# Query-half tiles of four batch entries in a fused attention and expert kernel: six position-term units instead of eight

## Chip, cores and metric

The kernel runs on all 8 cores of one Trainium2 chip. Each core takes 8 of the 64 batch entries (64 queries and 64 keys each, width 128) and works alone; no data passes between cores. The metric is the device time in microseconds of the slowest core, the median of several executions.

## The reference, cut to what matters

```python
# layernorm -> attention with relative positions -> residual -> layernorm -> one expert of 8 per row -> residual
qh, kh, vh = split16(ln(x) @ w_q), split16(ctx @ w_k), split16(ctx @ w_v)      # 16 heads of 8
ph = (pe[::-1] @ w_p)                                                          # 128 positions
ac = einsum('bhtd,bhsd->bhts', qh + b_u, kh)
bd = left_shift(einsum('bhtd,hmd->bhtm', qh + b_v, ph))     # row i is shifted by its own i
#   left_shift: out[i, j] = in[i, 127 - i + j] where j <= i, else 0
attn = softmax((ac + bd) / sqrt(8), over keys, masked)
x = x + (attn @ vh) @ w_o
idx = argmax(softmax(ln(x) @ Wg + bg))                       # one expert per row
x = x + (gelu(ln(x) @ W1[idx] + b1[idx]) @ W2[idx] + b2[idx])
```

Of the position term only the last 64 of the 128 positions are ever read, and query i reads positions 63-i to 63 of those 64. Queries 0 to 31 read only the last 32 of them.

## The kernel before, in words

A core's 512 query rows are four tiles of 128 rows (tile t holds batch entries 2t and 2t+1, all 64 queries of each). A tile has two units, one for eight heads each, so there are eight units u = 2t + hh. No compiler orders the work: five lists (PE_ORDER, DVE_ORDER, ACT_ORDER, POOL_ORDER, SP_ORDER, L40 to L79) give each engine's program, in order, and each engine stops at semaphore waits. A list item is a step and its index. The steps that the change and the prediction touch are:

- Start: x arrives in three transfers (L213); `stats1`, `root1`, `ln1` (DVE, POOL, DVE) normalise it, `xT` (PE, L490) turns it, `q` (L501) projects it, ACT adds the two biases (`qv` L331, `qu` L336) and makes block-diagonal keys (`kblk` L340). `warm`, `fill6` and `fill7` (L474, L478, L482) are matmuls of a zero tile into a bank that nothing reads; there are 27, 19 and 6 of them.
- `G` (PE, L523) multiplies a unit's queries with the positions, 2 banks of 256 columns; `gm` (DVE, L399) zeroes the positions that a row may not see and writes the unit to SBUF; `store` (SP, L232) writes the unit's 128 rows to DRAM in one transfer; `shift` (SP, L241) reads it back with a row pitch one element shorter, which shifts row i by i. Because the shift begins anew with every batch entry, it takes two transfers of 64 rows, one for each entry. SP waits in order: a `shift` that waits for its store holds the stores behind it.
- `S` (PE, L538 and L545) adds the mask and the products with the keys in PSUM: two mask matmuls, then one matmul for each of 2 entries and 2 banks, every one of 32 rows, 64 stationary columns and 256 moving columns. Unit u waits until unit u-2's banks have been read (`top_s`). `add` (DVE, L417) adds the shifted term to the scores head by head, eight instructions, and takes the row maxima. `sub` (POOL, L300) subtracts them, `exp` (ACT, L354) follows, `T` (PE, L560) turns the four 128x128 blocks, `pT` (ACT, L357) copies them out.
- `PV` (PE): the denominators (L573, ones as the stationary operand, 128 moving columns) and the products with the values (L579, values as the stationary operand, 64 moving columns), both with features on the partitions and queries as columns. `rden` (DVE, L421) inverts 128x128 denominators, `att` (DVE, L424) multiplies, `proj` (PE, L585) projects, `x1` (DVE, L429) adds the residual.
- Second half: `bn2`, `aggr2` (DVE), `root2`, `ln2` (POOL), `x2T` (PE, L590), `x2e` (ACT), `gate` (PE, L593), `top`, `key`, `first`, `oh` (DVE), `ohT`, `ohe`; then `U` (L610, first expert product, eight chunks), `pick` (L621, adds bias and refuses the other experts), `gelu` (ACT, L368), `Y` (L635, L637), `y` (DVE, L460) and the store of the result (L244). The second half of w1 and w2 are loaded (L225, L227) once the last `shift` has landed.

One fp32 matmul appears in the trace as two instructions. The read-back itself, which the change rewrites:

```python
for bp in range(2):
    rows = g_dram[first:last, 64 * bp:64 * bp + 64, 0:W]
    skew = bass.AP(rows.tensor, rows.offset + T - 1,
                   [[GROW - 1, T], [128 * GROW, last - first], [1, W]])
    sp.dma_start(bd[64 * bp:64 * bp + 64, first:last, :], skew).then_inc(S[f"bd{n}"], 16)
```

Of the kernel before, what the change touches and what calls it, by code (L numbers as in the profile page):

```python
# [5 lines left out]
F32 = mybir.dt.float32  # L6
# [6 lines left out]
CORES = 8  # L13
# [23 lines left out]
L_WV, L_ONES, L_WO, L_WG, L_ORDER, L_OTHERS, L_BG, L_END = 0, 128, 192, 320, 328, 336, 344, 352  # L37
# [14 lines left out]
DVE_ORDER = [
    ("stats1", 0), ("stats1", 1), ("ln1", 0), ("ln1", 1), ("pblk", 0), ("stats1", 2), ("gm", 0), ("gm", 1),
    ("ln1", 2), ("gm", 2), ("gm", 3), ("gm", 4), ("gm", 5), ("gm", 6), ("any", 0), ("gm", 7), ("add", 0),
    ("add", 1), ("add", 2), ("add", 3), ("rden", 0), ("att", 0), ("add", 4), ("x1", 0), ("bn2", 0), ("aggr2", 0),
    ("add", 5), ("rden", 1), ("add", 6), ("att", 1), ("add", 7), ("x1", 1), ("top", 0), ("bn2", 1), ("key", 0),
    ("aggr2", 1), ("first", 0), ("oh", 0), ("rden", 2), ("att", 2), ("top", 1), ("x1", 2), ("key", 1), ("first", 1),
    ("oh", 1), ("bn2", 2), ("aggr2", 2), ("rden", 3), ("att", 3), ("top", 2), ("x1", 3), ("key", 2), ("bn2", 3),
    ("aggr2", 3), ("first", 2), ("oh", 2), ("y", 0), ("top", 3), ("key", 3), ("first", 3), ("oh", 3), ("y", 1),
    ("y", 2), ("y", 3),  # L60
]
ACT_ORDER = [
    ("xTe", 0), ("qv", 0), ("qu", 0), ("xTe", 1), ("qv", 1), ("qu", 1), ("kblk", 0), ("xTe", 2), ("kblk", 1),
    ("qv", 2), ("kblk", 2), ("kblk", 3), ("qu", 2), ("val", 0), ("exp", 0), ("exp", 1), ("pT", 0), ("pT", 1),
    ("exp", 2), ("pT", 2), ("exp", 3), ("pT", 3), ("exp", 4), ("x2e", 0), ("exp", 5), ("pT", 4), ("pT", 5),
    ("exp", 6), ("exp", 7), ("ohe", 0), ("x2e", 1), ("pT", 6), ("pT", 7), ("gelu", 0), ("ohe", 1), ("x2e", 2),
    ("gelu", 1), ("ohe", 2), ("gelu", 2), ("x2e", 3), ("gelu", 3), ("gelu", 4), ("gelu", 5), ("ohe", 3),
    ("gelu", 6), ("gelu", 7),
# [3 lines left out]
    ("sub", 2), ("sub", 3), ("sub", 4), ("root2", 0), ("ln2", 0), ("sub", 5), ("sub", 6), ("sub", 7), ("root2", 1),  # L72
# [23 lines left out]
def xattn_moe_kernel(nc, x, front, posn, kin, late, mask, b12_in, w1_in, w2_in, out):  # L96
    x_t = x.rearrange("(n p) d -> p n d", p=128)
    o_t = out.rearrange("(n p) d -> n p d", p=128)
    g_dram = nc.dram_tensor("shifted_rows", (NU, 128, GROW), F32, kind="Internal").ap()

    ctx = ExitStack()
    with ctx:
        def sb(name, shape, dt=F32):
# [13 lines left out]
        wv = lt[:, L_WV:L_ONES]  # L117
        ones = lt[:, L_ONES:L_WO].rearrange("p (hh c) -> p hh c", hh=2)
# [4 lines left out]
        mask_u = sb("mask_u", [128, T], U8)  # L123
# [36 lines left out]
        rden = sb("rden", [128, NT, 128])  # L160
# [25 lines left out]
        g_ps = [ps[:, 2 * hh:2 * hh + 2, 0:W // 2] for hh in range(2)]  # L186
# [4 lines left out]
        pv_ps, den_ps, proj_ps = ps[:, 6, 0:128], ps[:, 6, 128:256], ps[:, 6, 256:256 + D]  # L191
# [16 lines left out]
        block = ctx.enter_context(nc.Block())  # L208

        @block.sync  # L210
        def _(sp):
# [36 lines left out]
        def _(pool):  # L248
# [3 lines left out]
            pool.memset(g_sb[:, :, W:GROW], 0.0).then_inc(S["zero_g"], 1)  # L252
# [452 lines left out]
```

## Time and profile before

| | us |
|---|---|
| median of 3 runs (lowest, highest) | 63.72 (63.66, 64.35) |
| the profiled execution, own time | 63.82 |
| its span, slowest core | 61.9 |
| spans of the eight cores | 60.5 to 61.9 |

The span runs from the first to the last instruction of the core; the own time of the profiled execution is 1.9 us longer. Times below are microseconds from the start of the span; PEld is TensorE's weight load. A busy TensorE is not TensorE at its peak, and matmuls that only fill count as busy too.

### The profile page before, as it was taken

What the parts mean: (1) busy time and instruction counts of PE and PEld (TensorE: products, weight loads), DVE (VectorE), ACT (ScalarE), POOL (GpSimd) and SP (SyncE); (2) the same over time, 40 slices, a digit from 0 to 9 for tenths busy, and PEclk for the clock granted to TensorE, in tenths of its full rate; (3) what the DMA queues carried; (4) which work ended last, traced back from release to release, by engine and by line L of the source; (5) the groups of instructions that cost most, each with busy time, mean ns of one, the idle gap of its engine ahead of it and who ended that gap; (6) DMA issues with size and microseconds to landing.
All of it is one profiled execution on the core that took longest, in us unless ns stands there. A gap on an engine that the chain in (4) does not pass through costs nothing.

```text
span 61.9 us, 1740 instructions; the slowest of 8 cores (60.5 to 61.9 us)
## 1 busy us (share of the span) xinstructions
PE 57.3 (93%) x622; PEld 38.9 (63%) x622; DVE 32.6 (53%) x203; ACT 24.9 (40%) x50; POOL 27.0 (44%) x41
## 2 busy tenths in 40 slices
PE   3997999999999999999999879999999999999950
PEld 1231653433752346447638379789999999999930
DVE  0035766934899079614996999838255404210110
ACT  0900343589070210761552088379550075313300
POOL 6960359888970606660089366800800620000000
PEclk9999999999999999999999999999999999999999
DMA  0697843547879895899504830000000000101101
GB/s 0 206 146 192 215 149 131 219 171 135 264 104 192 253 368 166 278 176 173 147 5 144 253 117 5 11 0 0 0 11 0 0 0 11 42 0 42 32 11 42
DMA packets 4840, 6.82 MB, mean 110 GB/s; under 512 B 768, under 2 KB 2272, under 8 KB 4832
## 3 DMA queue, kind: packets, MB, share of 16 engines
q1 hardware_dynamic: 4544, 6.45, 39.9%
q10 hardware_dynamic: 288, 0.27, 1.6%
q8 instruction: 5, 0.08, 0.5%
q14 instruction: 3, 0.02, 0.2%
HBM read 4.29 MB, written 2.42 MB: 108 GB/s over the span
## 4 chain that ended last, share of the span: by engine, by line
PE 72%; DVE 8%; DMA 7%; issue 4%; POOL 4%; SPq 1%; POOLq 0%
PE ps L635 12%; PE ps L610 11%; PE ps L478 7%; PE ps L545 7%; DMA x_in<-in_x 7%; PE ps L523 5%; PE ps L474 5%; DVE sc L417 3%; PE ps L560 3%; PE ps L621 3%; PE ps L573 3%; DVE xn L389 2%; PE ps L538 2%; PE ps L579 2%; PE ps L482 2%
## 5 line engine op out<-in xcount | busy, mean ns | idle before, releaser
L300 POOL TENSOR_TENSOR sc<-sc,top_s 128x512 f32<-128x512 f32 x8 | 8.3, 1042 | 10.3 <-DVE top_s L417 10.3
L417 DVE CUSTOM_DVE_ANT_0 sc<-ps,bd 128x64 f32<-128x64 f32 x64 | 9.9, 219 | 2.3 <-DMA bd<-shifted_rows 1.7
L474 PE MATMUL ps<-warm 128*128 128x512 bf16 x27 | 9.3, 474 | 1.0 <-POOL warm L249 1.0
L610 PE MATMUL ps<-x2T,w 128*128 128x128 f32 x64 | 8.7, 281 | 0.0
L635 PE MATMUL ps<-w,hm 128*128 128x128 f32 x64 | 8.6, 281 | 0.0
L635 PEld LDWEIGHTS ps<-w,hm 128*128 128x128 f32 x64 | 7.8, 192 | 0.0
L610 PEld LDWEIGHTS ps<-x2T,w 128*128 128x128 f32 x64 | 7.7, 192 | 0.0
L354 ACT ACTIVATE sc<-sc 128x512 f32<-128x512 f32 x8 | 5.0, 625 | 6.1 <-POOL sc L300 6.1
L399 DVE TENSOR_TENSOR g_sb<-ps,po 128x512 f32<-128x512 f32 x8 | 5.3, 687 | 3.1 <-PE ps L523 3.1
L474 PEld LDWEIGHTS ps<-warm 128*128 128x128 bf16 x27 | 3.0, 119 | 5.3 <-issue 3.8
L368 ACT ACTIVATE hm<-ps 128x512 f32<-128x512 f32 x8 | 4.7, 597 | 3.9 <-PE ps L621 3.9
L460 DVE TENSOR_TENSOR y<-ps,x 128x128 f32<-128x128 f32 x4 | 1.2, 292 | 9.3 <-PE ps L637 9.3
L357 ACT ACTIVATE probT<-ps 128x512 f32<-128x512 f32 x8 | 4.7, 596 | 3.3 <-PE ps L560 3.3
L421 DVE RECIPROCAL rden<-ps 128x128 f32<-128x128 f32 x4 | 3.8, 958 | 4.1 <-PE ps L579 4.1
L417 DVE DVE_READ_ACCUMULATOR2_ANT top_s<- 128x1 f32 x64 | 5.3, 83 | 0.2 <-issue 0.2
L305 POOL TENSOR_TENSOR rstd<-vare,mhalf 128x1 f32<-128x1 f32 x4 | 2.2, 561 | 7.1 <-DVE vare L438 7.1
L545 PE MATMUL ps<-kblk,qu 32*64 32x256 f32 x64 | 5.3, 400 | 0.0
L560 PE MATMUL ps<-fr,sc 128*128 128x128 f32 x32 | 4.9, 280 | 0.1
L478 PE MATMUL ps<-warm 128*128 128x512 bf16 x19 | 5.0, 382 | 0.0
L523 PE MATMUL ps<-pblk,qv 32*128 32x256 f32 x32 | 4.3, 424 | 0.0
L560 PEld LDWEIGHTS ps<-fr,sc 128*128 128x128 f32 x32 | 3.6, 140 | 0.9 <-ACT sc L354 0.2
L380 DVE BATCH_NORM_STATS2 stats<-x_in 128x6 f32<-128x128 f32 x4 | 1.1, 288 | 4.6 <-DMA x_in<-in_x 4.6
(84 smaller groups left out, 85.0 us busy)
## 6 DMA issues: line engine op xcount, KB each, us to landing
shifted_rows<-g_sb SPq DMA_DIRECT2D x8, 264.0 KB, 3.7
bd<-shifted_rows SPq DMA_DIRECT2D x16, 128.0 KB, 3.7
w<-in_w SPq DMA_DIRECT2D x2, 256.0 KB, 4.1
w<-in_w SPq DMA_DIRECT2D x1, 512.0 KB, 4.5
k_in<-in_kin SPq DMA_DIRECT2D x1, 320.0 KB, 6.1
out<-y SPq DMA_DIRECT2D x4, 64.0 KB, 1.5
lt<-in_late SPq DMA_DIRECT2D x1, 176.0 KB, 5.6
fr<-in_front ACTq DMA_DIRECT2D x1, 131.0 KB, 3.0
```

What stands on the lines that cost most here:

```text
L300: pool.tensor_tensor(sc[:, u, :, :], sc[:, u, :, :], top_s[:, u, :].unsqueeze(2).broadcast_to([128, HU, T]), ALU.subtract)\
L354: act.activation(sc[:, u, :, :], sc[:, u, :, :], ACT.Exp, scale=SCALE).then_inc(S["prob"], 1)
L357: act.activation(probT[:, u, :, :], turn_ps[u % 2].rearrange("p (q t) -> p q t", q=4), ACT.Copy)\
L399: dve.tensor_tensor(g_sb[:, u, 0:W].rearrange("p (g h c) -> p g h c", g=2, h=HG), g_ps[u % 2].rearrange("p g (h c) -> p g h c", h=HG), rea ...
L417: dve.tensor_tensor_reduce(sc[:, u, h, :], bank[:, at:at + T], bd[:, u, T * h:T * h + T], 1.0, -3.0e38, ALU.add, ALU.max, top_s[:, u, h:h ...
L474: pe.matmul(warm_ps, warm[:], warm[:].unsqueeze(1).broadcast_to([128, 4, 128]), start=True, stop=True)
L478: pe.matmul(ps[:, 6, :], warm[:], warm[:].unsqueeze(1).broadcast_to([128, 4, 128]), start=True, stop=True)
L523: last = pe.matmul(ps[:, g, 0:W // 2], qv[rows, 128 * t:128 * t + 128], pblk[rows, :, :].rearrange("p h c -> p (h c)"), start=True, stop=True)
L545: last = pe.matmul(ps[64 * bp:64 * bp + 64, g, 0:W // 2], qu[rows, T * b:T * b + T], kblk[rows, b, :, :].rearrange("p h j -> p (h j)"), st ...
L560: last = pe.transpose(turn_ps[u % 2][:, 128 * q:128 * q + 128], flat[:, 128 * q:128 * q + 128], ident)
L610: pe.matmul(hid_ps[n % 4][:, at:at + cols], w1[:, e * D:(e + 1) * D], x2T[:, t0:t1, :].rearrange("k t c -> k (t c)"), start=(e == e0), sto ...
L635: pe.matmul(y_ps[t % 2], hm[:, t, e, :], w2[:, e * D:(e + 1) * D], start=(e == 0), stop=False)
```

## The change

The rows of x are laid out on the host by query half: tiles 0 and 1 hold queries 0 to 31 of four batch entries each, tiles 2 and 3 queries 32 to 63. Tiles 0 and 1 then need 32 positions a head, so all 16 heads of such a tile are one unit of 512 columns; tiles 2 and 3 have two units each as before: six units. Rows of a unit are placed in DRAM so that one read of 128 rows shifts all four entries; for that the store is four transfers of 32 rows. For tiles 0 and 1 ACT spreads the 32 positions to 64 columns (`wide`, upper half zero). `S` has one matmul for each of 4 entries and 2 banks (32 stationary columns). `PV` has the probabilities as the stationary operand and the values with a column of ones for each head as the moving one (18 columns): queries on the partitions, 16 denominators a row. The result is turned by PE (`attT`) and copied by ACT (`attE`) ahead of `proj`. The five lists are written anew. The diff, cut to its core:

```diff
+TH = T // 2
+NG = 6
+SENT = W + TH
+GROW = SENT + TH
+VC = 2 * DK + 2
 PE_ORDER = [
+    ("warm", 11), ("warm", 1), ("xT", 0), ("pos", 0), ("warm", 2), ("q", 0), ("xT", 1), ("warm", 2), ("G", 0),
+    ("warm", 1), ("q", 1), ("warm", 2), ("k", 0), ("G", 1), ("xT", 2), ("warm", 3), ("q", 2), ("warm", 3), ("G", 2),
+    ("v", 0), ("G", 3), ("G", 4), ("fill6", 3), ("G", 5), ("fill6", 4), ("S", 0), ("fill6", 1), ("S", 1),
+    ("fill6", 6), ("S", 2), ("fill6", 3), ("S", 3), ("T", 0), ("S", 4), ("T", 1), ("S", 5), ("fill6", 1), ("PV", 0),
+    ("T", 2), ("fill7", 2), ("attT", 0), ("T", 3), ("proj", 0), ("S", 6), ("T", 4), ("PV", 1), ("S", 7), ("x2T", 0),
+    ("attT", 1), ("T", 5), ("proj", 1), ("gate", 0), ("U", 0), ("PV", 2), ("ohT", 0), ("T", 6), ("attT", 2),
+    ("pick", 0), ("x2T", 1), ("T", 7), ("proj", 2), ("gate", 1), ("U", 1), ("PV", 3), ("ohT", 1), ("U", 2),
+    ("attT", 3), ("U", 3), ("x2T", 2), ...
 DVE_ORDER = [
+    ("stats1", 0), ("stats1", 1), ("ln1", 0), ("ln1", 1), ("pblk", 0), ("stats1", 2), ("gm", 0), ("ln1", 2),
+    ("gm", 1), ("gm", 2), ("gm", 3), ("any", 0), ("gm", 4), ("gm", 5), ("add", 0), ("add", 1), ("add", 2),
+    ("add", 3), ("add", 4), ("rden", 0), ("att", 0), ("add", 5), ("x1", 0), ("bn2", 0), ("aggr2", 0), ("add", 6),
+    ("rden", 1), ("att", 1), ("add", 7), ("x1", 1), ("top", 0), ("bn2", 1), ("key", 0), ("first", 0), ("aggr2", 1),
...
 ACT_ORDER = [
...
+    ("qu", 2), ("kblk", 1), ("kblk", 2), ("kblk", 3), ("wide", 0), ("val", 0), ("wide", 1), ("exp", 0), ("exp", 1),
+    ("pT", 0), ("pT", 1), ("exp", 2), ("exp", 3), ("exp", 4), ("attE", 0), ("pT", 2), ("pT", 3), ("pT", 4),
...
 SP_ORDER = [
+    ("load", 0), ("store", 0), ("store", 1), ("shift", 0), ("store", 2), ("shift", 1), ("store", 3), ("shift", 2),
+    ("store", 4), ("shift", 3), ("store", 5), ("shift", 4), ("shift", 5), ("load", 1), ("load", 2),
 ]
+STORES = ((0, 0, 4, TH, TH), (1, 0, 4, TH, TH), (2, 0, 2, 0, T), (2, 2, 2, 0, T), (3, 0, 2, 0, T), (3, 2, 2, 0, T))
+SP_STORES = (0, 1, 2, 3)
+        def row_home(n, b):
+            rows = g_dram[n, 32 * b:32 * b + 32, 0:SENT]
+            return bass.AP(rows.tensor, rows.offset - 32 * b, [[GROW, TH], [1, SENT]])
                 if what == "store":
                     sp.wait_ge(S["gm"], n + 1)
-                    sp.dma_start(g_dram[n], g_sb[:, n, :]).then_inc(S[f"g_out{n}"], 16)
+                    for b in SP_STORES:
+                        sp.dma_start(row_home(n, b), g_sb[32 * b:32 * b + 32, n, :]).then_inc(S[f"g_out{n}"], 16)
                 elif what == "shift":
-                    for bp in range(2):
...
+                    sp.wait_ge(S[f"g_out{n}"], 64)
+                    rows = g_dram[n, :, 0:W]
+                    skew = bass.AP(rows.tensor, rows.offset + TH - 1, [[GROW - 1, 128], [1, W]])
+                    sp.dma_start(bd[:, n, :], skew).then_inc(S[f"bd{n}"], 16)
+                    for half in range(2):
+                        own = slice(TH * half, TH * half + TH)
+                        other = slice(T + TH * half, T + TH * half + TH)
+                        pool.tensor_tensor(query_of[:, half, :, :], ident[:, own].unsqueeze(1).broadcast_to([128, 4, TH]),
...
+                elif what == "wide":
+                    act.wait_ge(S[f"bd{n}"], 16)
+                    act.wait_ge(S["zero_wide"], 1)
+                    act.activation(wide[:, n, :, 0:TH], bd[:, n, :].rearrange("p (h j) -> p h j", h=H), ACT.Copy)\
+                       .then_inc(S["wide"], 1)
+                elif what == "attE":
+                    act.wait_ge(S["attT_ps"], n + 1)
+                    act.activation(attT[:, n, :], attT_ps, ACT.Copy).then_inc(S["attT"], 1)
         def _(dve):
+            dve.memset(g_sb[:, :, W:SENT], 0.0).then_inc(S["zero_g"], 1)
+            dve.memset(wide[:], 0.0).then_inc(S["zero_wide"], 1)
+            dve.wait_ge(S["zero_val"], 1)
+            dve.memset(val[0:64, :, :, 2 * DK], 1.0).then_inc(S["ones_val"], 1)
+            dve.memset(val[64:128, :, :, 2 * DK + 1], 1.0).then_inc(S["ones_val"], 1)
                 elif what == "add":
+                    t, hh = divmod(u, 2)
+                    if t < 2:
+                        dve.wait_ge(S["wide"], t + 1)
+                    else:
+                        dve.wait_ge(S[f"bd{u - 2}"], 16)
...
                 elif what == "rden":
-                    dve.reciprocal(rden[:, n, :], den_ps).then_inc(S["rden"], 1)
+                    dve.reciprocal(rden[:, n, :].rearrange("p (r h) -> p r h", h=2), pv_ps[:, :, 2 * DK:VC])\
+                       .then_inc(S["rden"], 1)
                 elif what == "G":
-                    for g in (2 * hh, 2 * hh + 1):
+                    t, g0, banks, c0, cn = STORES[n]
...
+                        last = pe.matmul(ps[:, g, 0:HG * cn], qv[rows, 128 * t:128 * t + 128],
+                                         pblk[rows, :, c0:c0 + cn], start=True, stop=True)
                 elif what == "S":
-                    for bp in range(2):
+                    for b in range(4):
                         for g in (2 * hh, 2 * hh + 1):
...
+                            last = pe.matmul(ps[TH * b:TH * b + TH, g, 0:W // 2], qu[rows, at:at + TH],
+                                             kblk[rows, 4 * b0 + b, :, :].rearrange("p h j -> p (h j)"), start=False,
+                                             stop=True, skip_group_check=True)
                 elif what == "PV":
+                    for r in range(PAIRS):
+                        for b in range(4):
+                            rows = slice(TH * b, TH * b + TH)
+                            last = pe.matmul(pv_ps[rows, r, :], probT[:, 2 * n + r // 4, r % 4, rows],
+                                             val[:, 4 * (n % 2) + b, r, :], start=True, stop=True)
+                elif what == "attT":
+                    pe.wait_ge(S["att"], n + 1)
+                    pe.transpose(attT_ps, att[:, n, :], ident).then_inc(S["attT_ps"], 1)
```

## Rows read from the trace of the kernel before

**Rows 1.** The page: busy time of the engines, and TensorE's granted clock by slices

```profile
PE 57.3 (93%) x622; PEld 38.9 (63%) x622; DVE 32.6 (53%) x203; ACT 24.9 (40%) x50; POOL 27.0 (44%) x41
...
PEclk9999999999999999999999999999999999999999
```

**Rows 2.** The chain of waits in order of time: start us, us, what

```profile
16.28 1.08 PE ps L511 x32
...
21.92 2.05 PE ps L478 x9
23.97 0.44 PE ps L560 x4
24.41 0.22 PE ps L538 x2
24.62 0.59 PE ps L545 x8
...
27.53 0.57 PE ps L573 x16
28.11 0.45 PE ps L579 x32
...
37.29 1.04 POOL sc L300
...
40.34 0.30 PE ps L590
...
59.63 0.29 DVE y L460
```

**Rows 3.** DVE's instructions in order of time, with what ended the idle time before

```profile
5.30 0.29 DVE L380 BATCH_NORM_STATS2 stats<-x_in 128x6 f32<-128x128 f32 x1 [1.65 <-DMA x_in<-in_x]
...
18.87 0.23 DVE L417 CUSTOM_DVE_ANT_0 sc<-ps,bd 128x64 f32<-128x64 f32 x1
...
21.86 0.23 DVE L417 CUSTOM_DVE_ANT_0 sc<-ps,bd 128x64 f32<-128x64 f32 x1 [1.74 <-DMA bd<-shifted_rows]
...
28.62 0.96 DVE L421 RECIPROCAL rden<-ps 128x128 f32<-128x128 f32 x1 [2.10 <-PE ps L579]
...
33.80 0.96 DVE L421 RECIPROCAL rden<-ps 128x128 f32<-128x128 f32 x1 [0.54 <-PE ps L579]
...
35.98 0.21 DVE L417 CUSTOM_DVE_ANT_0 sc<-ps,bd 128x64 f32<-128x64 f32 x1
...
37.13 0.08 DVE L417 DVE_READ_ACCUMULATOR2_ANT top_s<- 128x1 f32 x1
```

**Rows 4.** SP's queue in order of time

```profile
22.61 1.08 SPq L241 DMA_DIRECT2D bd<-shifted_rows  x2
...
32.27 0.34 SPq L225 DMA_DIRECT2D w<-in_w  x1
```

**Rows 5.** The DRAM tile of the shift: issue time (min/median/max) and time to landing

```profile
L241 SPq DMA_DIRECT2D bd<-shifted_rows x16: 444/553/607, 12.8 to 27.5; - x16
L232 SPq DMA_DIRECT2D shifted_rows<-g_sb x8: 320/530/553, 9.4 to 23.8; - x8
...
DMA to landing us min/median/max: 2.0/3.7/6.8
```

**Rows 6.** Stretches of 25 ns inside the first S: matmuls of L545 alone

```profile
18.15:18.18 0.03, 0.03 (x4) 0.03 (x4) 1.00 0.21 82
...
18.40:18.43 0.03, 0.03 (x7) 0.00 (x0) 1.00 0.90 333
```

**Rows 7.** Groups by line with shapes kept apart: busy us, mean ns, idle before

```profile
L399 DVE TENSOR_TENSOR g_sb<-ps,po 128x512 f32<-128x512 f32 x8 | 5.3, 687 | 3.1 <-PE ps L523 3.1
...
L354 ACT ACTIVATE sc<-sc 128x512 f32<-128x512 f32 x8 | 5.0, 625 | 6.1 <-POOL sc L300 6.1
...
L421 DVE RECIPROCAL rden<-ps 128x128 f32<-128x128 f32 x4 | 3.8, 958 | 4.1 <-PE ps L579 4.1
...
L361 ACT ACTIVATE x2T<-ps 128x128 f32<-128x128 f32 x4 | 1.1, 277 | 4.3 <-PE ps L590 4.3
...
L408 DVE RECIPROCAL any_key<-any_key 128x1 f32<-128x1 f32 x1 | 0.2, 165 | 0.0
```

More of the change, by code:

```diff
@@ L51 @@
 ]
 DVE_ORDER = [
[L53 to L57, printed above, removed]
@@ L64 @@
[L64 to L68, printed above, removed]
+    ("xTe", 0), ("qv", 0), ("xTe", 1), ("qu", 0), ("qu", 1), ("qv", 1), ("xTe", 2), ("kblk", 0), ("qv", 2),
@@ L198, in xattn_moe_kernel @@
         names = """front posn k_in late mask_in b12_in w1_in0 w1_in1 w2_in out
-            warm zero_val zero_g zero_oh mhalf mask_f mask_neg query_of ident_h any
+            warm zero_val ones_val zero_wide wide zero_g zero_oh mhalf mask_f mask_neg query_of ident_h any
             part_hi rest_1 part_mid rest_2 b_parts pick
             stats mv vare rstd xn xT_ps xT k_ps kblk pos_ps pblk v_ps val q_ps qv qu
-            G_ps gm S_ps top_s sub prob turned probT pv rden att proj x1 stats2 mv2 vare2 rstd2 xn2
+            G_ps gm S_ps top_s sub prob turned probT pv rden att attT_ps attT proj x1 stats2 mv2 vare2 rstd2 xn2
             x2T_ps x2T gate top key first onehot ohT_ps ohT U hm Y y""".split()
-        names += [f"{what}{u}" for what in ("g_out", "bd") for u in range(NU)]
+        names += [f"{what}{u}" for what in ("g_out", "bd") for u in range(NG)]
         names += [f"x_in{g}" for g in range(len(LN_TILES))]
@@ L403, in _ @@
                 elif what == "any":
                     dve.wait_ge(S["mask_f"], 1)
[L406 removed]
+                    dve.tensor_reduce(any_key[:, 0, :], mask_f[:, 1:3, :], AX, ALU.max).then_inc(S["any"], 1)
                     dve.wait_ge(S["any"], 1)
[L408 removed]
+                    dve.reciprocal(any_key[:, 1, :], any_key[:, 0, :]).then_inc(S["any"], 1)
@@ L409, in _ @@
                     dve.wait_ge(S["any"], 2)
-                    dve.tensor_tensor(any_key[:, 2:3], any_key[:, 0:1], any_key[:, 1:2], ALU.mult).then_inc(S["any"], 1)
+                    dve.tensor_tensor(any_key[:, 2, :], any_key[:, 0, :], any_key[:, 1, :], ALU.mult).then_inc(S["any"], 1)
                 elif what == "add":
                     dve.wait_ge(S["S_ps"], u + 1)
-                    group = [g for g, (a, b) in enumerate(READS) if a <= u < b][0]
-                    dve.wait_ge(S[f"bd{group}"], 32)
+                    t, hh = divmod(u, 2)
@@ L515, in _ @@
                 elif what == "G":
-                    t, hh = divmod(u, 2)
+                    t, g0, banks, c0, cn = STORES[n]
                     pe.wait_ge(S["qv"], ln_group(t) + 1)
                     pe.wait_ge(S["pblk"], 1)
-                    if t:
-                        pe.wait_ge(S["gm"], u - 1)
-                    for g in (2 * hh, 2 * hh + 1):
+                    if n:
+                        pe.wait_ge(S["gm"], (1, 2, 2, 3, 4)[n - 1])
+                    for g in range(g0, g0 + banks):
                         rows = slice(RG * g, RG * g + RG)
-                        last = pe.matmul(ps[:, g, 0:W // 2], qv[rows, 128 * t:128 * t + 128],
-                                         pblk[rows, :, :].rearrange("p h c -> p (h c)"), start=True, stop=True)
+                        last = pe.matmul(ps[:, g, 0:HG * cn], qv[rows, 128 * t:128 * t + 128],
+                                         pblk[rows, :, c0:c0 + cn], start=True, stop=True)
                     last.then_inc(S["G_ps"], 1)
@@ L527, in _ @@
                     t, hh = divmod(u, 2)
+                    half, b0 = divmod(t, 2)
                     pe.wait_ge(S["qu"], ln_group(t) + 1)
@@ L569, in _ @@
                         pe.wait_ge(S["x1"], n)
[L570 to L581 removed]
+                    pe.wait_ge(S["ones_val"], 2)
+                    for r in range(PAIRS):
[3 more added lines that the diff above has]
+                                             val[:, 4 * (n % 2) + b, r, :], start=True, stop=True)
                     last.then_inc(S["pv"], 1)
+                elif what == "attT":
+                    pe.wait_ge(S["att"], n + 1)
+                    pe.transpose(attT_ps, att[:, n, :], ident).then_inc(S["attT_ps"], 1)
                 elif what == "proj":
[L584 removed]
+                    pe.wait_ge(S["attT"], n + 1)
                     pe.matmul(proj_ps, attT[:, n, :], wo, start=True, stop=True).then_inc(S["proj"], 1)
@@ L680 @@
     b12[:, 0:E, :] = np.concatenate([f(L0_ffn_b1), f(L0_ffn_b2)], axis=1)
+    m = f(mask_1xSxS2_bf1)[0].view(np.uint8)
+    mask3 = np.stack([np.tile(m, (2, 1)), np.tile(m[:TH], (4, 1)), np.tile(m[TH:], (4, 1))], axis=1)
     same = {
@@ L684 @@
         "late": late,
-        "mask": np.tile(f(mask_1xSxS2_bf1)[0].view(np.uint8), (2, 1)),
+        "mask": mask3,
         "b12": b12.reshape(PARTS, 2 * D),
@@ L703 @@
     r = run_bass_kernel_spmd(nc, maps, core_ids=list(range(CORES)))
-    return np.concatenate([r.results[c]["out"] for c in range(CORES)], axis=0).reshape(B, T, D)
+    got = np.stack([r.results[c]["out"] for c in range(CORES)]).reshape(CORES, 2, NB, TH, D)
+    return np.ascontiguousarray(got.transpose(0, 2, 1, 3, 4)).reshape(B, T, D)
```

142 lines of the change are left out of this document (58 added, 84 removed), and 6 rows, old and new, of the table PE_ORDER.

## Prediction

> **What bounds the kernel now.** I read the page first, then the chain of waits, then DVE's and SP's instructions in order of time, and last the single groups for durations. The page gives TensorE 93% busy at full clock in every slice [rows 1]. That is no proof that it is the bound, because 52 of its matmuls are fills. The chain shows one: at 21.92 nine fills take 2.05 us, 0.23 each [rows 2]. DVE's rows tell what they cover. Add 0 starts at 18.87, add 1 only at 21.86, after 1.74 us of waiting for the shifted rows; DVE waits 2.10 us more for PV 0 and starts the first reciprocal at 28.62, waits 0.54 us for PV 1 before the second one at 33.80, and ends add 7 at 37.21 [rows 3]. From add 7 the chain runs through POOL (the subtract at 37.29, then the second layernorm) to x2T 1 at 40.34, and from there TensorE is busy without a gap until y 3 at 59.63 [rows 2]. So three stretches count: until add 0 (18.87), add 0 to add 7 (18.3 us, set by the arrival of the shifted rows, by DVE and by the fixed order), and x2T 1 to the end (19.3 us, TensorE's own work).
>
> **The change, part by part.**
>
> (a) Start, until S 0. DVE gets four memsets; the large one clears 2048 elements a row. No row shows a memset on DVE. At the 687 ns that DVE takes for 512 elements [rows 7] it is 2.75 us, at a free clear 0; with the small ones and a start near 0.75 DVE is done by 4.0 at the latest. The first statistics (0.7 us) then still fit ahead of the second part of x, for which DVE waited until 5.30 [rows 3]. Cost 0, hidden by that transfer; if x came at once, up to 1 us. Of eight masks two go, 2 x 0.69 = 1.4 us on DVE [rows 7]. I give this nothing: k now stands ahead of G 1, v (1.08 us [rows 2]) ahead of G 3, and `any` ahead of gm 4, so the last mask is still due near 18.8. S 0 starts at 18.2 (S and its add 0 end a little before and after 19); bounds 17.4 (both masks gained) and 19.5 (`any` held up on DVE). POOL's extra operation on 128 elements costs about a quarter to a half of the 1.04 us that 512 take [rows 2]; nothing asks POOL for anything before add 0 has ended, so 0.
>
> (b) Stores and reads. SP issued 24 transfers (8 stores, 16 reads); now 30 (24 stores, 6 reads). A store took 0.32 to 0.55 us to issue, median 0.53, a read 0.55 [rows 5]. Four stores of 32 rows are not in the trace: by those bounds 1.3 to 2.2 us a unit; I take 2.1, the median, since a read of 64 rows was issued no faster than a store of 128. A unit then holds SP for 2.1 + 0.55 = 2.65 us (before: 1.65), but there are six units and a quarter less data. Landing took 2.0 to 6.8 us, median 3.7 [rows 5]; the long ones fell where SP issued faster than the queues drained. At 0.53 MB in 2.65 us instead of 1.65 I take 3.5 for a store and 4 for a read. Walking SP's list: the first store was issued at 9.4 [rows 5], and with half the columns in G 0 unit 0 is masked at 9.1, its stores end at 11.2; the next masks I place at 11.5, 14.4 and 16.1, behind k and v in TensorE's list; unit 1 11.5 to 13.6; shift 0 13.6, lands about 18; store 2 to 16.5, shift 1 16.5, lands 21; store 3 to 19.2, shift 2 19.5, lands 24; store 4 to 22.1, shift 3 22.2, lands 26.7; store 5 to 24.9, shift 4 25.2, lands 29.5; shift 5 waits for its store until 27.9 and lands at 32, where the last read landed before too (w is loaded behind it at 32.27 [rows 4]). Since adds 0 and 1 both read unit 0, and 2 and 3 unit 1, the early adds are served sooner.
>
> On splitting a store the Trainium skill speaks against the change ("DMA: Bandwidth & Descriptors", the table of what to do: use one transfer of 128 partitions, because parts of it run on the same 16 engines and gain nothing). Here it would make the stores dearer in issue alone, which the 2.65 us hold.
>
> (c) ACT's copies for tiles 0 and 1: two of 512 elements, 0.63 us each as the exponentials [rows 7], ready at 18.6 and 21.6. Add 0 comes at 19.0 and add 2 at 22.1, so 0; the cover is 0.4 to 0.5 us, and what bd 0 or bd 1 is later than that comes back in full. The first exponential is queued behind the second copy, and ready at 21.4 itself.
>
> (d) S. A unit took 0.22 for the mask and 0.59 for eight matmul instructions [rows 2]; now sixteen, over eight positions of the array (32 rows by 32 columns) in place of four. Four started at once, the next four 0.25 us later [rows 6]: two rounds. If eight run at once it stays two rounds and 0.59; if only four do, it is four rounds, 0.59 + 2 x 0.25 = 1.1. The first is nearer: the four positions before differed in rows and in columns, and ran together in either direction. I take 0.81 a unit with the mask, as before; upper end +0.5 a unit.
>
> From S 0 to PV 0 TensorE's list was 5 S, 19 fills, 2 T: 5 x 0.81 + 19 x 0.23 + 2 x 0.44 = 9.3, from 18.0 to 27.3 (the chain shows 27.53). Now 6 S, 11 fills, 2 T: 4.9 + 2.5 + 0.9 = 8.3, so PV 0 at 26.5. The adds keep up with that: add 0 19.0 to 20.25 (1.23 us each: add 7 from 35.98 to 37.21 [rows 3]), add 1 to 21.5, add 2 22.1 to 23.35, add 3 23.55 to 24.8, add 4 to 26.1. The wait of 1.74 us goes; what is late next is TensorE's own list.
>
> (e) PV. Before 0.57 + 0.45 = 1.02 us [rows 2]. Now 32 matmuls, 64 instructions of 18 columns. The 32 of 64 columns ran at 14 ns each over four column groups, those of v at 34 ns over two [rows 2]. At 14 ns 64 make 0.9; v's period for one group, 68 ns, over four groups is 17 ns and makes 1.1. Unscaled, 34 ns, 2.2 is the far end. I take 1.0: the nearest row has the same stationary shape.
>
> (f) Reciprocal: 958 ns for 128 elements, 165 for one [rows 7], so 16 cost 165 + 15 x 6.2 = 0.26. Saved 0.7 a tile. Added on the way to `proj`: a turn by TensorE (0.11, a quarter of T's 0.44 [rows 2]), ACT's copy 0.28 [rows 7], and two hand-overs. The path PV to `proj` stays about 1.2 us, but DVE is free 0.7 us sooner.
>
> (g) From the first reciprocal to the end of add 7 DVE took 37.21 - 28.62 = 8.6 us [rows 3]. Now one add less lies in it (-1.23; add 4 is done before), two reciprocals are shorter (-1.4), the wait of 0.54 goes because PV 1 is needed only after add 6; new is that add 7 waits for S 7, which waits for add 6: 0.81 less the 0.55 of reciprocal and multiply in between, +0.3. 8.6 - 1.23 - 1.4 - 0.54 + 0.3 = 5.7; I take 6.0 for the hand-overs of the longer `proj` path. PV 0 ends at 27.5, so add 7 ends at 33.5, 3.7 sooner. The last read (32.0) is due when add 7 starts (32.3): barely in time.
>
> (h) From add 7 to x2T 1: 3.1 us before (37.21 to 40.34), now 3.3, because `first` stands ahead of the statistics: x2T 1 at 36.8. TensorE's list up to there (x2T 0, T 5, U 0, PV 2, T 6 and small ones, about 3.9 us from 32.6) is done at 36.5.
>
> (i) From x2T 1 TensorE needed 59.60 - 40.34 = 19.3 us. The same seven U, eight Y and PV 3 remain; T 7 (+0.44) and attT 3 (+0.11) come in, pick 0 (-0.22) is done before: 19.6. It ends at 56.4 to 56.5, 3.1 sooner. y 3 and its store follow as before.
>
> Sum: 63.82 (the profiled execution) - 3.1 = 60.7; it lay 0.1 over the median of 63.72, so I say 60.6. Without the waits of the longer path in (g) and with (a) at its near bound it is 59.2; with 0.15 more a unit of S and 0.3 of start, 62.1.
>
> **Rivals.**
> 1. *Four rounds in S.* Each of eight S takes 0.5 more, all on TensorE's list or between add 6 and add 7: 60.6 + 8 x 0.5 = 64.6, slower. For it: no row shows more than four positions at work. Against: (d).
> 2. *The reads become the bound (slower).* SP holds a read until four stores have landed. It decides once the last read lands after 35.98, where add 7 started before [rows 3]. With 5.5 us for each store and read from unit 2 on (the rows reach 6.8 [rows 5]; SP was held for store 4 until 22.61 [rows 4]): shift 2 at 21.5, store 4 to 24.2, store 5 to 26.9, shift 4 at 29.2, shift 5 at 31.9, landing 37.4; add 7 ends at 38.65, 5.1 late: 65.7. Against it: a quarter less data at a slower issue.
> 3. *A fixed cost for each small matmul.* At v's 34 ns unscaled, PV takes 2.2, four times 1.2 more: 65.4. For it: 18 columns are little work. Against: 14 ns for the 32 [rows 2]. The Trainium skill has such a rule ("TensorEngine Tiling (Array Packing)", Instruction Overhead: some 60 cycles a matmul whatever its columns). At 2.4 GHz that is an estimate of 25 ns, 1.6 us a PV and 63.0 in all; the 14 ns of [rows 2] do not bear it out across column groups.
> 4. *The clock.* Seven fills fewer, and waits that nothing fills; at half clock for 2 us near 28 to 34 it costs 1 to 2 us: 62. Against: it never fell [rows 1].
>
> **How the numbers follow.** Forecast 0.77, rival 1 0.08, rival 2 0.06, rival 3 0.04, rival 4 0.05. A measurement tells about 1%, 0.6 us, from no change. Faster by more takes the forecast, rival 4 and a little of 3: 0.83. Slower: most of 1, all of 2, half of 3: 0.13; the rest 0.04. Range 59.2 to 63.2: it leaves out the full price of rivals 1 and 2 and part of 3, and little below.
>
> **What would show it right or wrong.** Right: add 1 follows add 0 without a wait for the shifted rows; PV 0 starts near 26.5, add 7 ends near 33.5, x2T 1 stands near 36.8; the reciprocal takes about 0.26, S 0.8, PV 1.0; TensorE then has no gap. Wrong: sixteen matmuls of S over 1 us (1), waits of adds 4 to 7 for the shifted rows and SP's stores back to back (2), PV over 1.5 (3), a digit below 9 in the clock row (4). If S 0 is off from 18.2, the start is what I mis-sized.

## The result and the profile after

The changed kernel takes 60.02 us (median of 4 runs, 59.83 to 60.66) against 63.77 us, a ratio of 0.941 with a 95% interval of 0.932 to 0.950. The forecast was 60.6 us, its range 59.2 to 63.2. The profiled execution took 59.83 us, its span 57.9 us on the slowest core: 4.0 us less than in the trace of before, on both counts. (The trace of before is of core 6, this one of core 7; the spans of the eight cores lie between 57.0 and 57.9.)

The page, as in [rows 1]: TensorE is as busy as it was, at full clock, with 3.2 us less of work.

```profile
PE 54.1 (93%) x747; PEld 37.3 (64%) x747; DVE 29.3 (51%) x205; ACT 26.7 (46%) x56; POOL 26.5 (46%) x41
...
PEclk9999999999999999999999999999999999999999
```

The chain of waits, answering to [rows 2] (start, us, what):

```profile
17.77 0.21 PE ps L575 x2
17.98 0.59 PE ps L582 x16
...
19.70 1.40 PE ps L514 x6
...
26.58 0.67 PE ps L611 x50
...
33.58 1.04 POOL sc L310
...
36.80 0.30 PE ps L624
37.11 0.45 PE ps L597 x4
...
55.66 0.29 DVE y L496
```

L575 and L582 are S, L514 the fills, L611 PV 0, L624 x2T 1. Sixteen matmul instructions of S take the 0.59 us that eight took; PV takes 0.67 for 1.02; x2T 1 stands at 36.80 for 40.34, and TensorE ends at 55.64 for 59.60.

DVE's instructions, answering to [rows 3]:

```profile
1.43 1.76 DVE L396 MEMSET wide<- 128x2048 f32 x1 [0.38 <-issue]
...
18.68 0.23 DVE L449 CUSTOM_DVE_ANT_0 sc<-ps,wide 128x64 f32<-128x64 f32 x1 [0.94 <-PE ps L582]
...
19.84 0.22 DVE L449 CUSTOM_DVE_ANT_0 sc<-ps,wide 128x64 f32<-128x64 f32 x1
...
27.30 0.26 DVE L453 RECIPROCAL rden<-ps 128x16 f32<-128x16 f32 x1 [1.09 <-PE ps L611]
27.60 0.29 DVE L457 TENSOR_TENSOR att<-ps,rden 128x128 f32<-128x128 f32 x1
...
32.25 0.23 DVE L449 CUSTOM_DVE_ANT_0 sc<-ps,bd 128x64 f32<-128x64 f32 x1 [0.19 <-PE ps L582]
```

Add 1 (19.84) follows add 0 with no wait, where [rows 3] had 1.74 us. The reciprocal takes 0.26. Add 7 starts at 32.25 and ends at 33.5. SP's queue and the tile of the shift, answering to [rows 4, 5]:

```profile
23.98 2.25 SPq L249 DMA_DIRECT2D bd<-shifted_rows  x2
29.43 0.33 SPq L236 DMA_DIRECT2D w<-in_w  x1
```

```profile
L244 SPq DMA_DIRECT2D shifted_rows<-g_sb x24: 303/420/1097, 9.2 to 23.5; - x24
L249 SPq DMA_DIRECT2D bd<-shifted_rows x6: 338/421/428, 13.2 to 25.9; - x6
...
shifted_rows<-g_sb SPq DMA_DIRECT2D x24, 68.0 KB, 2.1
bd<-shifted_rows SPq DMA_DIRECT2D x6, 256.0 KB, 3.7
```

(The last two lines are from the page: KB each, and median us to landing.) A transfer is issued in 0.42 us (median), stores of 32 rows and reads of 128 alike. A store, now a quarter as large, lands in 2.1 us (median); a read, now twice as large, takes 3.7, the median of all these transfers before. The last read has landed at 29.4 (the load of `w` waits for it), 2.8 us before add 7 asks for it. That is the room on this core alone. On core 0 of the same execution the last read has landed at 31.4, and add 7 starts 0.2 us later:

```profile
31.45 0.33 SPq L236 DMA_DIRECT2D w<-in_w  x1
31.64 0.23 DVE L449 CUSTOM_DVE_ANT_0 sc<-ps,bd 128x64 f32<-128x64 f32 x1 [0.19 <-PE ps L582]
```

### The profile page after: what moved, and what is told of

The parts are those of the page before. It is cut to its first block, busy times and chain, and to the rows that moved or that the text cites. A ratio compares the mean times of both kernels' runs of the same rounds, so it can differ in the third digit from the quotient of the medians.

```text
span 57.9 us, 2004 instructions; the slowest of 8 cores (57.0 to 57.9 us)
## 1 busy us (share of the span) xinstructions
PE 54.1 (93%) x747; PEld 37.3 (64%) x747; DVE 29.3 (51%) x205; ACT 26.7 (46%) x56; POOL 26.5 (46%) x41
## 4 chain that ended last, share of the span: by engine, by line
PE 86%; POOL 5%; DVE 3%; issue 2%; POOLq 0%
PE ps L510 14%; PE ps L669 13%; PE ps L644 11%; PE ps L582 8%; PE ps L514 8%; PE ps L597 6%; PE ps L559 5%; PE ps L611 3%; PE ps L575 3%; PE ps L655 3%; DVE sc L449 2%; PE ps L547 2%; POOL sc L310 2%; PE ps L537 2%; PE ps L619 2%
## 5 line engine op out<-in xcount | busy, mean ns | idle before, releaser
L427 DVE TENSOR_TENSOR g_sb<-ps,po 128x512 f32<-128x512 f32 x6 | 4.1, 689 | 4.6 <-PE ps L559 4.6
L449 DVE CUSTOM_DVE_ANT_0 sc<-ps,wide 128x64 f32<-128x64 f32 x32 | 4.9, 221 | 2.2 <-PE ps L582 2.2
L510 PEld LDWEIGHTS ps<-warm 128*128 128x128 bf16 x25 | 3.0, 126 | 4.3 <-issue 2.8
L582 PE MATMUL ps<-kblk,qu 32*32 32x256 f32 x128 | 5.3, 386 | 0.0
L449 DVE CUSTOM_DVE_ANT_0 sc<-ps,bd 128x64 f32<-128x64 f32 x32 | 4.9, 220 | 0.3 <-PE ps L582 0.2
L514 PE MATMUL ps<-warm 128*128 128x512 bf16 x18 | 4.9, 383 | 0.0
L267 POOL TENSOR_TENSOR rstd<-vare,mhalf 128x1 f32<-128x1 f32 (+1 forms) x3 | 1.8, 608 | 4.6 <-DVE vare L412 4.6
L514 PEld LDWEIGHTS ps<-warm 128*128 128x128 bf16 x18 | 1.4, 97 | 3.3 <-issue 2.3
```

Of the source, the lines that this page charges most:

```text
L427: dve.tensor_tensor(g_sb[:, n, 0:W].rearrange("p (g h c) -> p g h c", g=banks, h=HG), ps[:, g0:g0 + banks, 0:HG * cn].rearrange("p g (h c) ...
L449: dve.tensor_tensor_reduce(sc[:, u, h, :], bank[:, at:at + T], moved, 1.0, -3.0e38, ALU.add, ALU.max, top_s[:, u, h:h + 1]).then_inc(S["to ...
L510: pe.matmul(warm_ps, warm[:], warm[:].unsqueeze(1).broadcast_to([128, 4, 128]), start=True, stop=True)
L514: pe.matmul(ps[:, 6, :], warm[:], warm[:].unsqueeze(1).broadcast_to([128, 4, 128]), start=True, stop=True)
L582: last = pe.matmul(ps[TH * b:TH * b + TH, g, 0:W // 2], qu[rows, at:at + TH], kblk[rows, 4 * b0 + b, :, :].rearrange("p h j -> p (h j)"), ...
```

## Experiments

**A longer reciprocal in the changed kernel.**

```diff
+                    dve.reciprocal(spare[:, n, :], ps[:, 6, 0:88])
                     dve.reciprocal(rden[:, n, :].rearrange("p (r h) -> p r h", h=2), pv_ps[:, :, 2 * DK:VC])
```

> The changed kernel with a second reciprocal of 88 elements a row (about 0.70 us) ahead of each of the four short ones; its output is not used. Theory (DVE's reciprocals stand on the path from PV 0 to add 7): rden 0 gives +0.7, rden 1 +0.5 (0.19 us of waiting for S 7 takes up a part), the two later ones nothing, so about +1.2 to +1.3 us: 61.2 to 61.4 against 60.0. Rival (TensorE's list sets the pace, DVE has room): 60.0 to 60.3.

61.43 us, ratio to before 0.961 (0.955 to 0.966): +1.4 us, about what the first theory has. The cores span 58.2 to 59.6. On the slowest one, core 0, which the trace shows, a part is something else, told in the last section. On the other seven the stretch from S 0 to TensorE's end grew by about 1.2 us (39.1 to 39.4 us, for 37.8 to 38.0 in the changed kernel). So in the new list short reciprocals are needed, at about the price that was expected of them. The price is paid in TensorE's list, which waits for the product `att` ahead of each of the first three turns:

```profile
27.86 0.33 PE L618 MATMUL ps<-fr,att 128*128 128x128 f32 x1 [0.23 <-DVE att L459]
32.49 0.33 PE L618 MATMUL ps<-fr,att 128*128 128x128 f32 x1 [0.27 <-DVE att L459]
37.83 0.33 PE L618 MATMUL ps<-fr,att 128*128 128x128 f32 x1 [0.59 <-DVE att L459]
```

On core 1, which has no other stop, the list falls behind by 0.45 us at each of the first two turns, by nothing more after the third (there the wait of 0.33 us ahead of x2T 1 goes), and by 0.3 at the fourth.

**A shorter reciprocal in the kernel before.**

```diff
+            dve.memset(rden[:], 1.0)
...
-                    dve.reciprocal(rden[:, n, :], den_ps).then_inc(S["rden"], 1)
+                    dve.reciprocal(rden[:, n, 0:16], den_ps[:, 0:16]).then_inc(S["rden"], 1)
```

> The kernel before, with the reciprocal of 16 columns in place of 128 (the other columns of the output multiply by 1 or by old values, so the attention is not normalised as in the reference). Theory (a fixed list gives back only what no fill holds): proj 0 stands behind five fills and S 5 behind it, so the first reciprocal's 0.7 us is lost and only the second one's counts: -0.7 us, 63.0 to 63.2. Rival (each reciprocal ahead of add 7 counts): -1.4 us, 62.3.

63.54 us, ratio 0.998 (0.997 to 1.000): next to nothing, and less than either theory. DVE's rows (the last instruction of add 7, and x1 1) and then TensorE's (ohT 0, T 7 and x2T 1) of this kernel:

```profile
36.21 0.22 DVE L418 CUSTOM_DVE_ANT_0 sc<-ps,bd 128x64 f32<-128x64 f32 x1
...
37.11 0.35 DVE L430 SCALAR_TENSOR_TENSOR x<-ps,any_key,x_in 128x128 f32<-128x128 f32 x1 [0.67 <-PE ps L586]
```

```profile
39.41 0.22 PE L598 MATMUL ps<-ident_h,onehot 128*128 128x128 bf16 x1
39.46 0.60 PE L561 MATMUL ps<-fr,sc 128*128 128x128 f32 x4
40.08 0.30 PE L591 MATMUL ps<-fr,xn 128*128 128x128 f32 x1
```

Add 7 ends at 36.4; in [rows 3] it ended at 37.21, so it is 0.8 us sooner. But the next step, x1 1, then waits 0.67 us for TensorE's proj 1 (L586), and x2T 1 comes only 0.26 us sooner, because TensorE is busy with its list (T 7 up to 40.0) and gets to x2T 1 no earlier. In the kernel before, DVE's path and TensorE's list arrived at x2T 1 within 0.3 us of each other, and shortening the one was worth nothing without the other.

**No wait for the reads in the kernel before.**

```diff
-                    dve.wait_ge(S[f"bd{group}"], 32)
+                    dve.wait_ge(S[f"bd{group - group % 2}"], 32)
...
-  bd[:, u, T * h:T * h + T]
+  bd[:, u - u % 2, T * h:T * h + T]
```

> The kernel before, with the adds of a tile's second unit reading the shifted rows of its first one (wrong rows for half of the heads), so that add 1 does not wait 1.74 us for its own. Theory (nine fills and the order hold T 0 and S 3 at 24): the wait goes and the time stays, 63.5 to 63.9. Rival (the wait itself was the price): 62.0 to 62.3.

63.68 us, ratio 1.000 (0.999 to 1.002). The wait of 1.74 us ahead of add 1 is gone from its trace (one of 0.97 us for the next unit's rows now stands ahead of add 2), and nothing comes of it; TensorE still begins T 0 at 23.71, behind nine fills.

**The same with six of the nine fills out.**

```diff
-("S", 2), ("fill6", 9), ("T", 0)
+("S", 2), ("fill6", 3), ("T", 0)
```

> The kernel before with the adds of a tile's second unit reading its first unit's shifted rows (wrong rows for half of the heads), and six of the nine fills ahead of T 0 taken out (1.37 us). Theory (the wait for the reads was kept by fills; with both gone the list moves up): -1.2 to -1.4 us, 62.3 to 62.5. Rival (another wait takes their place): 63.4 to 63.7. Second rival (TensorE's clock falls): a drop in the granted clock and 64 or more.

62.41 us, ratio 0.983 (0.979 to 0.986): -1.2 us. Its chain, and its first reciprocal:

```profile
21.80 0.75 PE ps L478 x3
22.56 0.44 PE ps L560 x4
```

```profile
27.21 0.96 DVE L421 RECIPROCAL rden<-ps 128x128 f32<-128x128 f32 x1 [2.09 <-PE ps L579]
```

T 0 is at 22.56 for 23.97, the first reciprocal at 27.21 for 28.62, and the rest of the kernel moves up with them. The wait was paid through the fills that were laid over it: the shifted rows have to come sooner, and the fills have to go. That the fills alone would not do is argued and not shown, as no run took them out alone. The rows of the kernel before give an estimate: the second exponential, which T 1 needs, ended at 25.24, so T 1 could have come at most 0.5 us sooner.

```profile
24.61 0.63 ACT L354 ACTIVATE sc<-sc 128x512 f32<-128x512 f32 x1 [2.71 <-POOL sc L300]
...
25.75 0.44 PE ps L560 x4
```

**The split turned round in the changed kernel: one store, four reads.**

```diff
-                    for b in SP_STORES:
-                        sp.dma_start(row_home(n, b), g_sb[32 * b:32 * b + 32, n, :]).then_inc(S[f"g_out{n}"], 16)
+                    sp.dma_start(g_dram[n, :, 0:SENT], g_sb[:, n, :]).then_inc(S[f"g_out{n}"], 16)
...
+                    for b in range(4):
+                        rows = g_dram[n, 32 * b:32 * b + 32, 0:W]
+                        skew = bass.AP(rows.tensor, rows.offset + TH - 1, [[GROW - 1, TH], [1, W]])
+                        sp.dma_start(bd[32 * b:32 * b + 32, n, :], skew).then_inc(S[f"bd{n}"], 16)
```

> The changed kernel with the split turned round: one store of 128 rows a unit and four reads of 32 rows, five transfers as before. Theory (SP issues the same number, and the last read lands 2.8 us before it is needed): 59.7 to 60.4, last read within 1.5 us of 29.4. Rival (the single read is what brings the shifted rows early): slower by 1 us or more, with waits of the adds for the shifted rows.

59.98 us, ratio 0.940 (0.935 to 0.945), the same as the changed kernel; the last read has landed at 28.9. "One read a unit" for its own sake brings nothing here: with five transfers a unit and six units, either split does as well.

**More stores in the changed kernel.**

```diff
+                    for b in range(1):
+                        sp.dma_start(spare_dram[n, b], g_sb[32 * b:32 * b + 32, n, :]).then_inc(S["spare"], 16)
```

> The changed kernel with one more store of 32 rows a unit, into a tensor that nothing reads: 6 x 0.42 us of SP's time. Theory (the reads have room: add 7 starts at 32.25, the last read lands at 29.4): it lands at about 31.9 and costs 0 to 0.4 us. Rival (the reads already are the bound): the 2.5 us come back, 62.5.

62.2 us, 2.2 us more where 0 to 0.4 was expected. With `range(3)`:

> As the run with one more store, with three a unit: 7.6 us of SP's time. Theory: the room of 2.8 us is used up; the last read lands near 37, add 7 starts there, and the time is 64 to 65, slower than the kernel before. Rival (nothing ever waits for the reads): 60.0 to 60.5.

68.6 us, ratio 1.073 (1.068 to 1.078), where 64 to 65 was expected. Both cost more than was expected, and the traces give two reasons. First, the reads come later than the added issue says, and it is not the last one that is missed first. One store more holds SP for 2.5 us in all, and the last read has landed at 33.2, 3.8 us later; but the traced core waits ahead of add 5 and add 6, for the reads of units 3 and 4, and not ahead of add 7:

```profile
28.77 0.23 DVE L454 CUSTOM_DVE_ANT_0 sc<-ps,bd 128x64 f32<-128x64 f32 x1 [0.93 <-DMA bd<-shifted_rows]
31.93 0.22 DVE L454 CUSTOM_DVE_ANT_0 sc<-ps,bd 128x64 f32<-128x64 f32 x1 [0.93 <-DMA bd<-shifted_rows]
```

The other cores of that execution differ: on core 0 no add waits and the span is 57.1 us, on core 6, at full clock, adds 5, 6 and 7 wait for 2.6 us together and it is 59.9. Three more stores hold SP for 7.6, and its rows show the last read landed at 39.3, 9.9 later.

```profile
34.23 1.03 SPq L253 DMA_DIRECT2D bd<-shifted_rows  x2
39.33 0.33 SPq L238 DMA_DIRECT2D w<-in_w  x1
```

Second, on some cores TensorE then has nothing to do and its clock falls. The run with one more store, in stretches of 2 us (for each engine busy us and instructions, in the order PE, PEld, DVE, ACT, POOL; then the granted clock, DMA share, GB/s):

```profile
30.00:32.00 2.00, 2.00 (x86) 1.29 (x86) 0.97 (x7) 1.18 (x2) 1.80 (x3) 1.00 0.95 210
32.00:34.00 2.00, 0.71 (x11) 0.41 (x4) 1.97 (x23) 0.28 (x1) 1.29 (x2) 0.96 0.18 60
34.00:36.00 2.00, 2.00 (x11) 2.00 (x10) 1.25 (x14) 1.25 (x3) 1.35 (x2) 0.50 0.84 229
```

TensorE is busy for 0.71 of 2 us, and in the next 2 us it is granted half its clock. Cores of that execution whose clock fell span 59.7 to 60.3, so on top of 59.9 at full clock the fall is the smaller part. So the expectation was wrong in taking the room of the last read on one core, 2.8 us, for the room of all reads: each add has its own, and on core 0 of the changed kernel add 7 had 0.2.

**Without the 11 fills between S 0 and PV 0.**

```diff
-("S", 0), ("fill6", 1), ("S", 1), ("fill6", 6), ("S", 2), ("fill6", 3), ("S", 3), ... ("S", 5), ("fill6", 1), ("PV", 0)
+("S", 0), ("S", 1), ("S", 2), ("S", 3), ... ("S", 5), ("PV", 0)
```

> The changed kernel without the 11 fills between S 0 and PV 0 (2.5 us of TensorE's list). Theory (they stand on the path by now, since the data comes earlier than the list asks for it): S 2 then waits for add 0 (20.0), S 3 for add 1 (21.1), PV 0 starts near 24.7 in place of 26.6, and the time falls by 1.9 us to about 58.1. Rival (they only cover waits that come back): 59.7 to 60.3. Second rival (TensorE's clock falls in the gaps): the granted clock shows a drop between 18 and 27, and the time is 60 or more.

62.42 us (five runs, 61.34 to 64.03): slower than with them. In each of the five executions three to seven of the eight cores were granted less than full clock (0.91 to 0.94 on the mean), in none of those of the kernel before beside them: the fall is what the edit does. The stretches of core 1 of the traced execution:

```profile
20.00:22.00 2.00, 0.88 (x18) 0.30 (x18) 1.91 (x27) 1.21 (x3) 1.04 (x1) 1.00 0.73 175
22.00:24.00 2.00, 1.66 (x32) 0.87 (x36) 2.00 (x29) 1.21 (x2) 1.62 (x2) 0.98 0.74 181
24.00:26.00 2.00, 2.00 (x22) 0.88 (x20) 1.41 (x19) 0.60 (x1) 1.51 (x2) 0.50 0.73 212
```

TensorE waits between 20 and 22 (busy 0.88), and from 24 on it runs at half its clock, 1.2 GHz. The 17 cores that kept the full clock in these executions had spans of 56.1 to 58.4 us, 56.8 in the middle, 0.9 us under the 57.7 of the changed kernel's cores. So the first theory holds for about half of its 1.9 us, and the second rival decides the time. Five of the traced cores besides stand still inside PV 2 for 0.5 to 1.0 us (see the last section). With nine more fills out it goes further:

> As the run without fills in S, and also without the 3 and 4 ahead of S 0 and the 2 ahead of attT 0. Theory: S 0 starts when the fifth mask is done (17.1 for 17.8) and attT 0 when att 0 is (0.4 sooner): another 0.6 to 1.0 us, 57.1 to 57.6, unless the reads (29.4) are late for add 7. Rival (nothing more, or a fallen clock): 58 or more.

64.56 us, every core below full clock in every execution (0.83 to 0.92).

**A small step from the changed kernel.** T 7 ahead of x2T 1, alone:

```diff
-("x2T", 1), ("T", 7), ("proj", 2)
+("T", 7), ("x2T", 1), ("proj", 2)
```

> The changed kernel with T 7 ahead of x2T 1 in TensorE's list, where TensorE waits 0.33 us for the second layernorm of tile 1. Theory: T 7's probabilities are ready at 35.3, so the wait is filled: -0.2 to -0.4 us, 59.6 to 59.8. Rival (another step sets the tail): 60.0.

60.18 us, ratio 0.947 (0.944 to 0.951): no gain. TensorE's wait of 0.33 us ahead of x2T 1 is gone, but one of 0.23 ahead of gate 1 takes its place, and in the traced core PV 2 took 1.04 us for 0.76 in the timeline. With three fills out besides (`fill6` 6 to 4, `fill7` 2 to 1):

> As the run with T 7 ahead, and three fills fewer (two ahead of S 2, one ahead of attT 0: 0.7 us). Theory: S 2 can follow add 0 at 20.0 and attT 0 att 0 at 27.9, so another 0.4 to 0.6 us: 59.0 to 59.3. Rival (the clock falls on some cores, as without any fills): some cores below 1.0, and 60 or more.

59.81 us, ratio 0.941 (0.937 to 0.945): the clock holds (0.997 and up on all cores), most cores span 56.4 to 57.7, and the slowest of eight is not measurably better than in the changed kernel. The traced execution shows why not. On seven of its cores S 0 to TensorE's end takes 37.3 to 37.5 us, 0.5 less than the 37.8 to 38.0 of the changed kernel, as the theory has it. The eighth, core 7, takes 38.6 and is the slowest: its add 7 waits for the last read.

```profile
32.01 0.22 DVE L449 CUSTOM_DVE_ANT_0 sc<-ps,bd 128x64 f32<-128x64 f32 x1 [0.98 <-DMA bd<-shifted_rows]
```

No version was found that clearly beats the changed kernel.

**PV made as long as before.**

```diff
-                    for r in range(PAIRS):
+                    for r in (0, 1, 2, 3, 0, 1, 2, 3, 4, 5, 6, 7):
```

> The changed kernel with 16 of the 32 matmuls of each PV made twice (the same values into the same places), so that PV takes about 1.0 us as the old form did, for 0.67: 4 x 0.33 us more on TensorE's list. Theory (that list sets the pace from S 0 on, so a shorter PV is a gain in full): +1.2 to +1.4 us, 61.1 to 61.4. Rival (the reads and DVE set it, PV has room): 60.0 to 60.4.

Its runs lie at 68.5 us and above, with the granted clock below 1.0 on nearly all cores (0.95 to 0.97 on most of them in the runs that come nearest). That is far over either theory, and it does not tell what PV's length is worth: the edit brought the clock down. The execution that was traced took 101.6 us and cannot speak for the others, but it shows one way to it. On its core 0 TensorE stands still right behind PV 0 and again inside PV 1, with nothing in the profile that it waits for:

```profile
31.49 0.69 PE L597 MATMUL ps<-fr,sc 128*128 128x128 f32 x4 [1.40 <-issue]
37.70 0.25 PE L611 MATMUL ps<-val,probT 128*32 128x18 f32 x6 [1.47 <-issue]
```

From 40 to 42 us this core is granted half its clock, for 0.75 until 38. On cores 1 to 3 TensorE stops inside PV 1 too, for 1.2 to 1.7 us. Whether this is what lowered the clock in the other executions is not shown.

## Why the prediction was right

Step by step, as forecast and as the trace after has it:

| step | forecast | measured |
|---|---|---|
| (a) S 0 starts | 18.2 | 17.77 |
| (a) large memset on DVE | 0 to 2.75, hidden | 1.76, hidden (DVE done at 3.5) |
| (b) four stores and a read on SP | 2.65 | 2.1 (5 x 0.42, medians) |
| (b) last read landed | 32 | 29.4 (28.0 to 31.4 on the other cores) |
| (d) S with its mask | 0.81 | 0.80 |
| (d) PV 0 starts | 26.5 | 26.6 |
| (e) PV | 1.0 | 0.67 |
| (f) reciprocal | 0.26 | 0.26 |
| (g) add 7 ends | 33.5 | 33.5 |
| (h) x2T 1 | 36.8 | 36.80 |
| (i) x2T 1 to the end of TensorE | 19.6 | 18.8 |

The mis-sized term is (i), by 0.76 us. Of that, PV 3 explains 0.33 (0.67 where I took 1.0). Further, T 7 now runs while gate 1 would have waited (gate 1 takes 0.14 for 0.32), and the U and Y groups of eight came out at 0.89 us five times, for once in the trace of before, instead of at 0.95. In (e) I bounded an instruction from below at 14 ns, the pace of 64 columns; 64 instructions of 18 columns in 0.67 us are 10.5 ns each.

Two entries of the table are right by some luck. S 0 came 0.43 us sooner than forecast, and from S 0 to PV 0 the list took 8.8 us for 8.3; the two errors cancel in PV 0's start. And (g) adds 0.3 us because S 7 waits for add 6. It does not: unit u waits for unit u-2, so S 7 waits for add 5, and it began at 31.3, before add 6 ended at 31.56. Add 7 still waited for S 7, 0.19 us, because S 7 stands behind PV 1 in TensorE's list.

Rival 3, a fixed cost for each small matmul, falls with the 10.5 ns: it is not to be seen in TensorE's time here, where the instructions are spread over four column groups. The rule of the Trainium skill ("TensorEngine Tiling (Array Packing)", Instruction Overhead, some 60 cycles a matmul) does not hold as such a cost. Rival 1 falls with S's 0.59: sixteen instructions over eight positions of the array took no longer than eight over four. Rival 2 did not come about, because issue took 0.42 and not 0.53 us and a store landed in 2.1 and not 3.5; but it was near: add 7 had 0.2 us of room on core 0, and one store more a unit cost 2.2 us. Rival 4 did not come about either, but the runs without fills show that it was as near.

What the forecast had too simple is the reason. I named the wait for the shifted rows and DVE's path as what the change takes away, though (h) has TensorE's list reach x2T 1 only 0.3 us before DVE's path. The runs on the kernel before say that neither is worth anything alone: the wait ahead of add 1 gone is 0.0 us, short reciprocals 0.1 to 0.2. The time is the length of TensorE's written-out list, as far as the data keeps up with it. From S 0 to its end that list shrank from 41.6 us (18.00 to 59.60) to 37.9 (17.77 to 55.64), by 3.7; it is the same on all eight cores within 0.2 us, and the spans differ by when S 0 starts. Counted from the lists and the rows: 12 fills fewer from there on (25 to 13) at 0.225 are 2.7; PV four times 0.35 is 1.4; four turns more at 0.11 take 0.45 back: 3.65. Earlier shifted rows and shorter reciprocals are what let the list be that short. The run with the wait and six fills gone shows 1.2 us of it on the kernel before, the run with long reciprocals shows 1.2 to 1.4 of it being lost again on the new one. PV's share is only counted, not shown, because the run that should have shown it lost its clock. Ahead of S 0 little was gained (0.2 us): the time of the two masks that went is covered by seven new fills.

## What to carry to other kernels

In a program whose order is written out by hand, a wait that has been covered with fill work no longer shows as a wait: taking its cause away gives nothing until the fills are taken out too, so count the fills of a stretch before you price a wait there. Take them out only as far as the data then keeps TensorE at work, because a gap can cost more in the clock than it saves. With two paths that meet within some tenths of a microsecond, test each alone before you credit either. And where the time is that of the slowest of eight cores, read a wait's room on all of them and for each transfer: 2.8 us on one core was 0.2 on another.

## What the runs showed of the hardware

- The clock falls late and for long. In the run without the 11 fills, core 1 is without work for 1.1 of the 2 us from 20 to 22; the grant is 1.00 until 22, 0.98 on the mean until 24, and then 0.50 until 30, in which TensorE is busy throughout. Not every such gap does it: cores 0, 2 and 4 have the same two waits there (0.69 and 0.28 us), and cores 2 and 4 fall to 0.50 while core 0 stays at 1.00.
- A DMA of 32 rows is issued in the same 0.42 us as one of 128 (medians of 24 stores and 6 reads).
- Within PV, whose instructions follow each other at 10 ns, TensorE sometimes stands still with nothing in the profile that it waits for. The traced core of the run with long reciprocals, TensorE in order of time:

```profile
34.72 0.36 PE L613 MATMUL ps<-val,probT 128*32 128x18 f32 x18
36.00 0.58 PE L613 MATMUL ps<-val,probT 128*32 128x18 f32 x46 [0.92 <-issue]
```

Eighteen of the 64 run, then 0.92 us pass. The stop stands behind the same eighteenth instruction of PV 2 on core 6 of the changed kernel (0.37 us) and on three cores of the run with one store and four reads (0.65). In the run without the 11 fills it stands behind the 29th on five cores, 11 instructions later: so it belongs to a place in TensorE's program, and not to the data. The traces' DMA records show what happens at that time: ahead of the stop above a transfer of 16 KB, of the kind `instruction`, runs from 32.58 to 34.64 (the view is of 32.5 to 34.7):

```profile
q8 instruction: 1, 0.02, 5.9%
```

In all 20 stops of 0.3 us or more inside PV or right behind it that have no releaser, over all traces, TensorE goes on 1.3 to 1.6 us after such a transfer has ended. So it looks as if TensorE waits there for its own instructions; no run was made to show it.
